# Graph layer with attention on 8 cores: the prologue's loads and sums in another order, the z2 sum seven tiles ahead

## What was changed

`LEAD` goes from 6 to 7, `SPLIT_AHEAD` from 7 to 8, `WARM` from 8 to 9; `STAGES` stays 9. The loads go out as x0, w0, w1, x1, w2, w3, x2, ..., and the adjacency tiles are issued as x tiles land. The v sum comes in two halves between z2 tiles, and the splits follow that order.

```diff
 STAGES = 9
 X_RING = 12
 ADJ_RING = 12
-LEAD = 6
-SPLIT_AHEAD = 7
-WARM = 8
+LEAD = 7
+SPLIT_AHEAD = 8
+WARM = 9
...
             sp.dma_start(a_col[:, :, :], a_sa).then_inc(a_loaded, 16)
-            for k in range(KT):
-                sp.dma_start(w_t[:, k, :], w_sa_t[k]).then_inc(w_t_loaded[k], 16)
-            for n in range(CHUNKS + STAGES):
+            load(0)
+            load_w_t(0)
+            load_w_t(1)
+            load(1)
+            load_w_t(2)
+            load_w_t(3)
+            for n in range(2, CHUNKS + STAGES):
                 load(n)
...
                     pool.wait_ge(z2_steps, j - ADJ_RING + 1)
                     pool.wait_ge(masked, j - ADJ_RING + 1)
+                elif 1 <= j < 3:
+
+                    wait_raw(pool, j - 1)
+                elif j >= 3:
+                    wait_raw(pool, j - 2)
                 nc.gpsimd.dma_start(adj[:, j % ADJ_RING, :], adj_t[j]).then_inc(adj_loaded[j % ADJ_RING], 16)
...
+            load_adj(0)
             nc.gpsimd.memset(ones[:, :], 1.0).then_inc(ones_ready, 1)
...
-            for j in range(ADJ_RING):
+            for j in range(1, ADJ_RING):
                 load_adj(j)
...
             split_hi(0)
+            split_w_t_hi(0)
+            split_w_t_hi(1)
             split_hi(1)
+            split_w_t_hi(2)
+            split_w_t_hi(3)
+            split_hi(2)
             act.wait_ge(v_summed, 1)
             nc.scalar.mul(v_hi, v_bank[:, :], -STEEP).then_inc(v_hi_ready, 1)
-            split_hi(2)
...
             steep(0)
+            split_hi(6)
             weights_hi(0)
             steep(1)
-            split_hi(6)
+            split_hi(7)
...
-            sum_v()
             sum_z2(0)
+            sum_v((0, 1))
+            sum_z2(1)
+            sum_v((2, 3))
+            sum_z2(2)
             spread_v(1, v_l_bank, v_l_spread)
             spread_v(0, v_r_bank, v_r_spread)
-            sum_z2(1)
-            sum_z2(2)
+            sum_z2(3)
+            sum_z2(4)
             spread_l()
-            for j in range(3, LEAD):
+            for j in range(5, LEAD):
                 sum_z2(j)
...
             dve.wait_ge(v_l_spread, 1)
-            for c in range(CHUNKS):
-                left(c)
+            left(0)
+            left(1)
+            split_lo(4)
+            left(2)
+            left(3)
...
             mask(0)
             right(1)
             weights_lo(0)
-            split_lo(6)
+            split_lo(7)
```

More of the change, by code:

```diff
@@ L252, in load, with load_w_t @@
                 sp.dma_start(raw(n), source).then_inc(done, 16)
+            def load_w_t(k):
+                sp.dma_start(w_t[:, k, :], w_sa_t[k]).then_inc(w_t_loaded[k], 16)
             sp.dma_start(a_col[:, :, :], a_sa).then_inc(a_loaded, 16)
-            for k in range(KT):
-                sp.dma_start(w_t[:, k, :], w_sa_t[k]).then_inc(w_t_loaded[k], 16)
-            for n in range(CHUNKS + STAGES):
+            load(0)
[5 more added lines that the diff above has]
+            for n in range(2, CHUNKS + STAGES):
                 load(n)
@@ L394, in normalise, with split_w_t_hi @@
                     .then_inc(chunk_ready, 1)
-            for o in range(KT):
+            def split_w_t_hi(o):
                 act.wait_ge(w_t_loaded[o], 16)
@@ L469, in _, with sum_v @@
         def _(pe):
-            def sum_v():
+            def sum_v(blocks):
                 pe.wait_ge(a_spread, 2)
-                for o in range(KT):
+                for o in blocks:
                     block_o = slice(o * P, (o + 1) * P)
@@ L480, in sum_v @@
                                            stop=(o == KT - 1))
-                ins.then_inc(v_summed, 1)
+                if KT - 1 in blocks:
+                    ins.then_inc(v_summed, 1)
             def spread_v(h, into, done):
@@ L665, in _, with split_w_t_lo @@
             nc.vector.tensor_tensor(a_lo_halves, a_halves, a_hi_halves.bitcast(F32), ALU.subtract).then_inc(a_spread, 1)
-            for o in range(KT):
+            def split_w_t_lo(o):
                 dve.wait_ge(w_t_hi_ready, o + 1)
@@ L669, in _ @@
                     .then_inc(w_t_lo_ready, 1)
+            split_lo(0)
+            split_w_t_lo(0)
+            split_w_t_lo(1)
             dve.wait_ge(ones_ready, 1)
@@ L674, in _ @@
                                         ALU.mult).then_inc(pick_ready, 1)
-            split_lo(0)
             split_lo(1)
+            split_w_t_lo(2)
+            split_w_t_lo(3)
+            split_lo(2)
             dve.wait_ge(v_hi_ready, 1)
@@ L679, in _ @@
                 .then_inc(v_lo_ready, 1)
-            split_lo(2)
+            split_lo(3)
             dve.wait_ge(v_l_spread, 1)
-            for c in range(CHUNKS):
-                left(c)
+            left(0)
[3 more added lines that the diff above has]
+            left(3)
             dve.wait_ge(l_dots, CHUNKS)
@@ L687, in _ @@
                                     l_col[:, :, None].to_broadcast([P, CHUNKS, CH]), ALU.mult).then_inc(l_diag_ready, 1)
-            split_lo(3)
             right(0)
-            split_lo(4)
             split_lo(5)
+            split_lo(6)
             mask(0)
```

## The computation

```python
# x (3327, 512), adj (3327, 3327) of zeros and ones, float32
sum_ = adj @ x
attn_a = sigmoid(concat([sum_, x], 1) @ Wa.T + ba);  attn_b = sigmoid(concat([sum_, x], 1) @ Wb.T + bb)
h = x @ W_sa
scores = (h @ a_sa[0, :512])[:, None] + (h @ a_sa[0, 512:])[None, :]
e = where(adj != 0, exp(-leaky_relu(scores, 0.01)), 0)
attn = e / (e.sum(1, keepdims=True) + 1e-5)
layer = sigmoid(attn_a * (attn @ h) + attn_b * (adj @ (x @ W_gcnb) + b_gcnb))
return layernorm(x + layer)
```

## The kernel as it stood

| | |
|---|---|
| time, median of 3 runs | 149.36 us (149.11 to 149.96) |
| profiled execution, slowest core's span | 147.3 us (all cores 145.7 to 147.3) |
| TensorE busy | 136.6 us, 93% |
| VectorE busy | 118.1 us, 80% |
| ScalarE busy | 78.3 us, 53% |
| GpSimd busy | 37.7 us, 26% |
| moved by DMA | 17.28 MB, mean 117 GB/s |

### One profiled run, no edit

The page is one execution under the profiler, slowest core; times in us unless marked ns, Lnnn a source line. Parts: engine busy times, 40 slices in busy tenths (PEclk is TensorE's granted clock), DMA queues, the critical chain, the costliest instruction groups (busy, mean ns, idle before and its releaser), DMA issues. The chain is left out here.

```text
span 147.3 us, 2160 instructions; the slowest of 8 cores (145.7 to 147.3 us)
## 1 busy us (share of the span) xinstructions
PE 136.6 (93%) x680; PEld 123.1 (84%) x680; DVE 118.1 (80%) x232; ACT 78.3 (53%) x167; POOL 37.7 (26%) x78
## 2 busy tenths in 40 slices
PE   7888999999999999999999999999999999999910
PEld 7656799999899999898998989999989677777810
DVE  3365999986999999999999999999989515645773
ACT  3534486553474756665656568687865508031240
POOL 7940000007633240607070620010000000044160
PEclk9999999999999999999999999999999999999995
DMA  4999999580486346253647514220000000002204
GB/s 52 274 271 310 304 309 334 135 205 6 97 279 163 100 90 169 41 185 114 188 138 187 145 71 142 76 73 0 0 0 0 0 4 0 0 0 58 60 0 116
DMA packets 10820, 17.28 MB, mean 117 GB/s; under 512 B 1713, under 2 KB 5249, under 8 KB 10809
## 3 DMA queue, kind: packets, MB, share of 16 engines
q1 hardware_dynamic: 7065, 11.61, 27.3%
q0 software_dynamic: 3744, 5.54, 15.5%
HBM read 16.29 MB, written 0.85 MB: 116 GB/s over the span
## 5 line engine op out<-in xcount | busy, mean ns | idle before, releaser
L520 PE MATMUL bank<-e_hi,x_hi 128*128 128x416 f32 x104 | 37.3, 359 | 1.1 <-DVE e_lo L634 0.6
L504 PE MATMUL bank<-adj,x_hi 128*128 128x416 f32 x104 | 36.7, 353 | 0.8 <-DVE x_lo L608 0.8
L504 PE MATMUL bank<-adj,x_lo 128*128 128x416 f32 x104 | 36.5, 351 | 0.0
L521 PE MATMUL bank<-e_lo,x_hi 128*128 128x416 f32 x104 | 36.4, 350 | 0.0
L522 PE MATMUL bank<-e_hi,x_lo 128*128 128x416 f32 x104 | 36.4, 350 | 0.0
L378 ACT ACTIVATE e_hi<-u,c_col 128x416 fp32r<-128x416 f32 x26 | 16.7, 644 | 25.3 <-DVE u L629 25.3
L292 POOL TENSOR_TENSOR gate_product<-x_own,w_row 128x512 f32<-128x512 f32 x8 | 12.8, 1604 | 54.6 <-ACT summed_product L436 29.7
L520 PEld LDWEIGHTS bank<-e_hi,x_hi 128*128 128x128 f32 x104 | 19.5, 188 | 4.1 <-DVE e_lo L634 3.8
L602 DVE CUSTOM_DVE_ANT_0 product<-stage,v_r 128x512 bf16<-128x512 f32 x22 | 22.8, 1034 | 0.0
L504 PEld LDWEIGHTS bank<-adj,x_hi 128*128 128x128 f32 x104 | 19.5, 188 | 1.8 <-issue 1.6
L366 ACT ACTIVATE u<-l_row,r_col 128x416 f32<-128x416 f32 x26 | 16.7, 644 | 7.6 <-DVE r_col L602 7.5
(11 more groups left out here) (106 smaller groups left out, 174.7 us busy)
## 6 DMA issues: line engine op xcount, KB each, us to landing
stage<-x_dram SPq DMA_DIRECT2D x22, 256.0 KB, 3.4
adj<-adj_t_dram POOLq DMA_DIRECT2D x26, 208.0 KB, 4.7
q<-w_sa_t_dram SPq DMA_DIRECT2D x4, 256.0 KB, 4.3
x_own<-x_dram SPq DMA_DIRECT2D x4, 256.0 KB, 8.7
stage<-w_gcnb_dram SPq DMA_DIRECT2D x4, 256.0 KB, 3.0
stage<-w_sa_dram SPq DMA_DIRECT2D x4, 256.0 KB, 3.0
out_dram<-y SPq DMA_DIRECT2D x3, 208.0 KB
w_row<-w_gate_row_dram SPq DMA_DIRECT2D x2, 256.0 KB, 16.3
```

Source lines behind the costliest of these rows:

```text
L504: ins = nc.tensor.matmul(z2[k][:, 0:OWN], part[:, d], adj[:, j % ADJ_RING, :], start=(j == 0 and part is hi), stop=(j == LAST and part is lo))
L520: nc.tensor.matmul(z1[k][:, 0:OWN], hi[:, d], e_hi[:, s, :], start=(j == 0), stop=False)
L521: nc.tensor.matmul(z1[k][:, 0:OWN], hi[:, d], e_lo[:, s, :], start=False, stop=False)
```

## Forecast, written ahead of the run

It took VectorE's chain through ScalarE to pace the loop, with loads now landing inside it: about 19 us lost, 0.6 to 1.6 gained, 149.4 + 17.6 = 167. It predicted 166.5 us, range 160 to 171.

## Timing with the edit

The edit cost 18.2% of the run time.

The changed kernel takes 176.88 us (median of 4, 175.74 to 177.10) against 149.66 us for the kernel before (median of 4, 149.11 to 150.68): 1.182 times, 95% interval 1.176 to 1.189, or 27.2 us more. Spans by core go from 145.7 to 147.3 us before to 170.6 to 173.9 us after, so every core pays, and the mean granted clock of TensorE over the whole span is hardly other (0.957 to 0.984 after, 0.972 to 0.990 before). Two executions further down (151.91 and 163.51 us) were slow ones, in which the cores of one die run longer at a lower clock, and ratios and intervals leave them out.

What follows compares the result with a forecast made beforehand.

Steps and rivals of the forecast that it cites:

- where it is lost and by what: Loop, steps j=9 to 17: a load waits for a dot of the step that splits its piece; about 19 us lost.
- the size in the loop: Loop: eight steps at 2.0 us is 16, the weight of j=9 1.5, later weights 4 x 0.3; about 19 us lost.
- the first late weight: Loop, step j=9: only the weight waits for a dot of that same step, adding 1.5 us.
- four weights that land behind their x tile: Loop: weights landing behind their x tile add 4 x 0.3 us.
- TensorE's tile ahead: Prologue: one more z2 tile before the first z1, 8 matmuls, about 1.5 us, mostly not collected because VectorE's chain counts.
- the prologue's term: Prologue, together with VectorE's shorter chain: 0.6 to 1.6 us gained.
- the shorter VectorE chain: Behind the wait for the gate vectors: one x split of 0.6 us less; with the prologue, 0.6 to 1.6 us gained.
- a lower clock from longer idle: TensorE: longer idle could lower its clock and add more loss; no size given.

## Afterwards

### Why the prediction was right and wrong

**Right: where it is lost and by what.** The prediction said that with eight tiles split ahead and nine staging slots, the load of a piece waits for the dot product of the very step that splits it, so that a landing stands inside the loop. That is the main cause of the measured 27.2 us. With the longer lead and the splits one tile further ahead alone, in the old prologue, the kernel took 171.9 us against 150.1; with eleven slots in place of nine and nothing else other it took 149.9 against 149.6. So the nine slots cost 22 us there, and the changed kernel lost 20.4 us between tiles 4 and 25. The new prologue makes the rest: the changed kernel's 176.9 us are 5.0 us more than the 171.9 us of the lead alone, with nine slots in both.

**Right: the size in the loop.** The prediction put it at 19 us: eight waits of 2.0 us for x tiles, 1.5 us for the first late weight, 1.2 us for four weights that land behind their x tile. The eight late x tiles in the trace after (waits of VectorE before x_lo):

```profile
75.74 0.69 DVE L631 TENSOR_TENSOR x_lo<-stage,x_hi 128x512 fp32r<-128x512 f32 x1 [2.26 <-ACT x_hi L368]
...
82.62 0.69 DVE L631 TENSOR_TENSOR x_lo<-stage,x_hi 128x512 fp32r<-128x512 f32 x1 [2.85 <-ACT x_hi L368]
...
89.08 0.69 DVE L631 TENSOR_TENSOR x_lo<-stage,x_hi 128x512 fp32r<-128x512 f32 x1 [2.16 <-ACT x_hi L368]
...
95.85 0.69 DVE L631 TENSOR_TENSOR x_lo<-stage,x_hi 128x512 fp32r<-128x512 f32 x1 [2.75 <-ACT x_hi L368]
...
102.65 0.69 DVE L631 TENSOR_TENSOR x_lo<-stage,x_hi 128x512 fp32r<-128x512 f32 x1 [2.24 <-ACT x_hi L368]
...
108.94 0.69 DVE L631 TENSOR_TENSOR x_lo<-stage,x_hi 128x512 fp32r<-128x512 f32 x1 [2.26 <-ACT x_hi L368]
114.78 0.69 DVE L631 TENSOR_TENSOR x_lo<-stage,x_hi 128x512 fp32r<-128x512 f32 x1 [2.20 <-ACT x_hi L368]
...
120.10 0.69 DVE L631 TENSOR_TENSOR x_lo<-stage,x_hi 128x512 fp32r<-128x512 f32 x1 [2.38 <-ACT x_hi L368]
```

They sum to 19.1 us; less the 0.19 us that such a wait has anyway, 8 x 0.19 = 1.5, it is 17.6 us. The weights add 1.58 + 0.67 + 0.94 = 3.2 us, and one x split of 0.6 us less stands in this part. 17.6 + 3.2 - 0.6 = 20.2 us, against 20.4 measured between the starts of e_lo of tiles 4 and 25. A late x tile cost 2.2 us rather than 2.0, which is most of the difference to the forecast.

**Right in its outcome: TensorE's tile ahead is mostly not collected.** The prediction said that VectorE paces the loop, so that 1.5 us of work moved ahead on TensorE would be worth little. With the lead of seven and eleven slots in the old prologue the time moved by a factor of 1.0023 (0.9994 to 1.0052). That VectorE paces the loop fits the traces of that kernel: with one x split of 0.6 us fewer between tiles 4 and 25, the stretch took 73.5 us in place of 74.2 (medians of eight cores). But there was a plainer reason that the prediction didn't see. Ahead of the first z1 matmul TensorE had no gap to fill: in the kernel before, no core's TensorE is idle from the matmuls that spread the row l, near 18 us, to its first z1 matmul, at 23.5 us in the median. The tile ahead moved that matmul to 26.0 us.

**Wrong: the prologue's term.** The prediction gave the prologue and the shorter VectorE chain a gain of 0.6 to 1.6 us and looked there only at TensorE and at the split that moves ahead. Neither gain came. With the lead and eleven slots in the old prologue the split was missing from the loop, but tile 4 was reached at 38.4 in place of 36.9 us, so it was only moved. And the prediction did not follow v, the sum that everything after it needs, through the new order: up to tile 4 the changed kernel lost 6.1 us in the profiled cores. With the 149.4 us of the kernel before, that alone puts the time outside the range: 149.4 + 19 + 6.1 = 174.5 us, and the loop's 1.4 us more comes on top. By whole kernels the new order cost 5.0 us. TensorE in the changed kernel stood idle three times ahead of a z2 tile, ahead of both halves of v and ahead of its spreads (timeline, TensorE):

```profile
7.73 0.46 PE L524 MATMUL bank<-adj,x_hi 128*128 128x416 f32 x1 [2.46 <-DMA adj<-adj_t_dram]
...
13.11 0.46 PE L524 MATMUL bank<-adj,x_hi 128*128 128x416 f32 x1 [0.65 <-DMA adj<-adj_t_dram]
...
17.76 0.45 PE L524 MATMUL bank<-adj,x_hi 128*128 128x416 f32 x1 [1.49 <-DMA adj<-adj_t_dram]
```

Then v's first copy and its right row on ScalarE, and the row l, in the same kernel:

```profile
16.31 0.60 ACT L422 ACTIVATE z_hi<-bank 128x512 fp32r<-128x512 f32 x1 [2.71 <-PE bank L498]
...
20.51 0.59 ACT L425 COPY v_r<-bank 128x512 f32<-128x512 f32 x1 [3.09 <-PE bank L509]
...
25.24 0.51 ACT L429 COPY l_row<-bank 128x416 f32<-128x416 f32 x1 [3.10 <-PE bank L513]
```

Before, these three started at 12.23, 16.16 and 18.89 us. The first e can't start without them, and VectorE's chain from the first e on sets the rest. The steps add up over the eight cores (medians): v's first copy is 3.8 us late, v's right row 3.8, the row l 5.5, where the split of piece 4 and z2 tile 4, which waits for it, now stand between v's spreads and that row, and the first mask 6.7.

With ten slots, finishing the v sum ahead of z2 tile 1 and moving z2 tile 2 behind v's spreads gave back 2.3 us, letting the adj loads go without waiting for x tiles 2.0 us, both 3.7 us. Two shares remain that no run took apart: the last transposed weight, taken at 12.06 us in place of 7.71; and the split of piece 6, put between the first exp and the first mask. In the changed kernel exp started at 25.84 and the mask at 27.73, 1.9 us later; before it was 19.50 and 20.17, 0.7 us.

**Half right: a lower clock from longer idle.** The prediction offered it as more loss on top, outside its sum. The clock did fall. The granted clock of TensorE in forty equal slices of the span, in tenths, before and after:

```profile
PEclk9999999999999999999999999999999999999995
...
PEclk9969999999999999999969969999999999999995
```

The two slices of 6 in the loop, 87 to 91 and 100 to 104 us, are stretches at the lower level, 1.2 GHz: the granted clock is 0.50 from 88 to 90 and from 102 to 104 us. Ahead of the second TensorE had waited 2.03 us for e_lo. Five of the eight cores show such a stretch in the loop after, none before. It added nothing that shows: from tile 4 to 25 those five took 93.7 to 94.8 us and the other three 92.5 to 95.3.

### What to carry to other kernels

When a lookahead grows by one, count for each piece of the stream which release its buffer waits for, and with what lies between that release and the use; a ring that held before by one step's time can put a whole landing into each step, and a mixed stream (here tiles and weights) must be counted piece by piece, as ten slots freed the tiles and not the weights. Find the engine that paces the loop before giving another one a head start, look whether that other one is idle at all where the work is put, and follow the chain to that engine's first instruction through every queue that a reorder touches: in an in-order queue, work that waits for a load holds back all that stands behind it, as TensorE's 4.6 us of waits for adj did here with v.

### What was not expected of the hardware

In the changed kernel TensorE fell to its lower clock in the midst of the prologue. In the profiled core it ran small matmuls up to 5.27 us and stood idle for 2.46 us until 7.73 us. Its 416-column matmuls then start 0.19 us apart up to 8.59 us and 0.35 us apart from 8.85 us on; 512-column matmuls stand 0.43 us apart up to 12.03 us and 0.23 us apart at 14.71 us. In the kernel before, the 512-column matmuls stand 0.43 us apart from 6.01 to 9.85 us and faster from there. So the slow stretch was not longer (3.2 us against 3.8 us), it came later. The stages of the changed kernel (busy of TensorE and its weight loads, VectorE, ScalarE, GpSimd; granted clock; DMA share, GB/s):

```profile
4.00:8.00 4.00, 1.54 (x7) 1.25 (x7) 0.69 (x1) 0.72 (x2) 0.96 (x5) 1.00 1.06 247
8.00:12.00 4.00, 4.00 (x13) 3.51 (x13) 2.52 (x6) 2.38 (x4) 1.05 (x2) 0.58 0.99 311
```

The granted clock of 0.58 there is mostly the lower level, 1.2 GHz. In the kernel before the row for 4 to 8 us has 1.00 beside the same spacing of 0.43 us, so at the start of a trace the spacing of matmuls is the better witness.

A load of 256 KB to the staging ring never landed in less than 2.5 us in the loop of either kernel; for x tiles the median there was 2.6 us in both. In the Trainium skill, the page "DMA: Bandwidth & Descriptors", section on the anatomy of one DMA, puts a transfer at about 2.0 us plus its bytes at 436 GB/s, fitted on the GpSimd path; an estimate by that page is 2.6 us, and the loads of this trace, issued by SyncE, agree.
